# A Mamba-2 scan that carries its own output projection, with the state summed in PSUM

### What does this kernel compute?

```python
def _mamba2(x, ...):            # once forward, once on the flipped sequence
    z, xBC, dt = split(x @ W_in.T)
    xBC = silu(conv1d(xBC)); xs, Bm, Cm = split(xBC)
    def step(state, inp):       # 32 heads, state 64 x 128 each
        state = state * dA_t[:, :, None, None] + einsum(dt_t, B_t, x_t)
        return state, einsum('bhpn,bn->bhp', state, C_t)
    y = scan(step) + Dskip * xs
    return _rmsnorm(y * silu(z), norm_w) @ W_out.T
out = concatenate([y_fwd, y_bwd], -1) @ proj_W.T + proj_b
return residual + out
```

### What does the change do?

The order becomes projection 0, fold 0 with scan 0, projection 1, fold 1 with scan 1, experts. Within a scan:

- PE sums the new state: U gets Btok x xw and then the identity times the decayed state, which DVE now writes in bf16; ACT evicts U to the bf16 state. DVE's add is gone.
- PE sums the output of a block: DIAG gets the identity times OFF's scaled copy (bf16), eight products with a diagonal matrix of D (two 64-column matmuls per head in place of one), and the part within the chunk. DVE's add and GpSimd's two scalings are gone; xw is made by DVE in the projection stage, stored to DRAM and loaded with xs and z.
- yn is gone. PE transposes the block that was just gated, ACT evicts it, and PE multiplies it by the folded weights inside the scan (8 matmuls of 512 columns per block, 5 blocks late). DVE scales the projection by the norm's factor and adds it to the residual rows, which are loaded from DRAM and stored back per chunk and direction.
- The transposed results no longer go through DRAM. The loads for projection 0, projection 1 and the folds start in the stage ahead of their use, and the experts' first weights and tokens during scan 1. The bias of the projection is added in the experts' stage.

The diff, cut to its core:

```diff
-    ydram = [internal(f"ydram{d}", [D_INNER, T], BF16) for d in range(2)]
+    xw_dram = [internal(f"xw{d}", [NTT, 128, D_INNER], BF16) for d in range(2)]
...
+    def p_xw_dve(v, d, k):
...
+                v.tensor_tensor(
+                    bass.AP(xws[i % 3], 0, [[4 * 256, 128], [256, 4], [64, 4], [1, 64]]),
+                    bass.AP(stg[w % 4], 0, [[4 * 256, 128], [256, 4], [64, 4], [1, 64]]),
+                    bass.AP(wcol, q * 128 + (t // 2 - 1) * 4, [[512, 128], [32, 4], [1, 4], [0, 64]]),
+                    ALU.mult).then_inc(s_xwd, 1)
...
+    def out_pe(pe, d, j):
+
+        gc, q = d * 16 + j // 4, j % 4
+        h = q // 2
+        if q == 0:
+            pe.wait_ge(s_ytf, 4 * (gc + 1))
+        if q % 2 == 0 and gc:
+            pe.wait_ge(s_o, 2 * (gc - 1) + h + 1)
+        for f in range(q % 2 * 8, q % 2 * 8 + 8):
+            m = pe.matmul(pb[h][:], yTb[gc % 2][:, f * 128:(f + 1) * 128],
+                          wf[:, f * D + h * 512:f * D + (h + 1) * 512],
+                          start=(f == 0), stop=(f == 15))
...
     def ssd_block_pe(pe, d, g):
...
         if g + 1 < 64:
             decays_pe(pe, d, g + 1)
...
+            if g > 4:
+                pe.wait_ge(s_t1, d * 60 + g - 4)
...
             pe.wait_ge(s_su, n - 3)
...
+            pe.matmul(OFF[:], BC[1][:, kk * 128:(kk + 1) * 128], S16[:, cols],
                       start=True, stop=True).then_inc(s_off, 1)
+        if g >= 5:
+            out_pe(pe, d, g - 5)
         if n:
             pe.wait_ge(s_su, n)
-        pe.matmul(U[:], Btok[:], xwb[gc % 2][:, cols], start=True, stop=True).then_inc(s_u, 1)
+        i = pe.matmul(U[:], Btok[p][:], xwb[p][:, cols], start=True, stop=(ki == 0))
+        if ki:
+            pe.wait_ge(s_ts, d * 60 + g - 3)
+            i = pe.matmul(U[:], id16[:], tSb[(d * 60 + g - 4) % 2][:], start=False, stop=True)
+        i.then_inc(s_u, 1)
+        if g:
+            yt_pe(pe, d, g - 1)
         pe.wait_ge(s_gl, n + 1)
         if n:
-            pe.wait_ge(s_t2, n)
-        pe.matmul(DIAG[:], id16[:], xDb[gc % 2][:, b * 512:(b + 1) * 512],
-                  start=True, stop=False)
+            pe.wait_ge(s_yg, n)
+        if ki:
+            pe.wait_ge(s_t1, d * 60 + g - 3)
+            pe.matmul(DIAG[:], id16[:], t1b[(d * 60 + g - 4) % 2][:], start=True, stop=False,
+                      skip_group_check=True)
         for h in range(8):
             at = b * 512 + h * 64
+            pe.matmul(DIAG[:, h * 64:(h + 1) * 64],
+                      diagD[:, (b * 8 + h) * 128:(b * 8 + h + 1) * 128], xsb[p][:, at:at + 64],
+                      start=(ki == 0 and h == 0), stop=False, skip_group_check=True)
...
     def ssd_block_act(a, d, g):
         if g + 1 < 64:
             decays_act(a, d, g + 1)
+        if g:
+            yt_act(a, d, g - 1)
+        n, b = d * 64 + g, g % 4
+        a.wait_ge(s_u, n + 1)
+        a.activation(S16[:, b * 512:(b + 1) * 512], U[:], AF.Identity).then_inc(s_su, 1)
+        if g % 4 == 1 and g > 4:
             square_act(a, d, g // 4 - 1)
...
+    def out_dve(v, d, c, h):
...
+        v.scalar_tensor_tensor(xt[p][:, sl], pb[h][:], yrs[:, p:p + 1], xt[p][:, sl],
+                               ALU.mult, ALU.add).then_inc(s_o, 1)
...
     def ssd_block_dve(v, d, g):
...
         if ki:
-            v.wait_ge(s_su, n)
-            v.tensor_tensor(view(tSb), view(S16, b * 512, D_INNER), by_head(eend[d]), ALU.mult)
-            v.wait_ge(s_yg, n)
             v.wait_ge(s_off, d * 60 + g - 3)
-            v.tensor_tensor(view(t1b), view(OFF), by_head(ecum[d]), ALU.mult).then_inc(s_t1, 1)
...
+            v.wait_ge(s_dg, n - 1)
+            v.tensor_tensor(view(t1b[(d * 60 + g - 4) % 2]), view(OFF), by_head(ecum),
+                            ALU.mult).then_inc(s_t1, 1)
+            v.wait_ge(s_su, n - 3)
+            v.wait_ge(s_u, n - 1)
+            v.tensor_tensor(view(tSb[(d * 60 + g - 4) % 2]), view(S16, b * 512, D_INNER),
+                            by_head(eend), ALU.mult).then_inc(s_ts, 1)
         if g + 1 < 64:
             decays_dve(v, d, g + 1)
...
-            v.tensor_tensor(t1b[:], DIAG[:], t1b[:], ALU.add).then_inc(s_t2, 1)
-            v.wait_ge(s_u, n + 1)
...
-            v.tensor_tensor(S16[:, cols], tSb[:], U[:], ALU.add).then_inc(s_su, 1)
-            v.wait_ge(s_t2, n + 1)
-            v.tensor_tensor(ygb[p][:, cols], t1b[:], zsb[p][:, cols], ALU.mult).then_inc(s_yg, 1)
...
+        v.wait_ge(s_dg, n + 1)
+        v.tensor_tensor(ygb[p][:, cols], DIAG[:], zsb[p][:, cols], ALU.mult).then_inc(s_yg, 1)
+        if b == 2 and ki < 15:
+            setup_dve(v, d, ki + 1)
+        if b == 2 and ki:
+            out_dve(v, d, ki - 1, 0)
+        if b == 0 and ki >= 2:
+            out_dve(v, d, ki - 2, 1)
...
-            mamba_pe(pe, 0, None)
+            proj_pe(pe, 0)
             fence(pe, "pe", 5)
-            mamba_pe(pe, None, 0)
-            mamba_pe(pe, 1, None)
+            fold_pe(pe, 0)
+            scan_pe(pe, 0)
             fence(pe, "pe", 6)
-            mamba_pe(pe, None, 1)
+            proj_pe(pe, 1)
             fence(pe, "pe", 7)
-            out_pe(pe)
+            fold_pe(pe, 1)
+            scan_pe(pe, 1)
             fence(pe, "pe", 8)
```

More of the change, by code:

```diff
@@ L942, in build_program @@
     cbr = [R.tile(f"cbr_{i}", [96, 128], BF16) for i in range(4)]
[L943 to L948, removed]
+    R = Region(C_AT, LIMIT)
@@ L949, in build_program @@
+    pT = R.tile("pT", [128, NCH * D], BF16)
+    ring_at = R.at
+    wmb = [R.tile(f"woutm_{i}", [128, NCH * 128], BF16) for i in range(4)]
+    R2 = R.rest()
+    R = Region(C_AT, LIMIT)
+    yTb = [R.tile(f"yT_{i}", [128, D_INNER], BF16) for i in range(2)]
+    ygb = [R.tile(f"yg_{i}", [128, D_INNER], BF16) for i in range(2)]
+    xt = [R.tile(f"x_tile{i}", [128, D], F32) for i in range(2)]
+    R = Region(ring_at, ring_at + 8 * 1024)
     dt_a = R.tile("dt_a", [128, 512], F32)
     csp = R.tile("csp", [128, NTT * 96], BF16)
-    R = Region(XR_BASE, LIMIT)
@@ L952, in build_program @@
[L952 to L959, removed]
@@ L960, in build_program @@
-    Btok = R.tile("Btok", [128, 128], BF16)
-    t1b = R.tile("t1", [128, 512], F32)
-    tSb = R.tile("tS", [128, 512], F32)
+    R = R2.rest()
+    rawb = [R.tile(f"raw_{i}", [128, T + 3], BF16) for i in range(2)]
+    stg = [R.tile(f"xs_stage_{i}", [128, 4 * 256], BF16) for i in range(4)]
+    xws = [R.tile(f"xw_stage_{i}", [128, 4 * 256], BF16) for i in range(3)]
+    R = R2.rest()
+    S16 = R.tile("state16", [128, D_INNER], BF16)
+    sqb = R.tile("square", [128, D_INNER], BF16)
+    t1b = [R.tile(f"t1_{i}", [128, 512], BF16) for i in range(2)]
@@ L978, in build_program @@
     s_xst, XST0 = x_ld, 64
+    s_xwt = [S(f"s_xwt{i}") for i in range(3)]
+    s_xwd, s_wr = S("s_xwd"), S("s_wr")
     s_wdt, s_pad, s_ip, s_ipf, s_cv, s_cvo = (S("s_wdt"), S("s_pad"), S("s_ip"), S("s_ipf"),
@@ L1193, in p_stored_sp @@
             sp.wait_ge(s_xst[r], XST0 + 16 * 8 * (d + 1))
+        for r in range(3):
+            sp.wait_ge(s_xwt[r], 16 * ((32 * (d + 1) + 2 - r) // 3))
     def p_start_dve(v, d):
@@ L1198, in p_start_dve @@
         v.memset(rawb[1][:, lo:lo + 3], 0.0).then_inc(s_pad, 1)
+        v.tensor_tensor(bass.AP(diagD, 0, [[NHEADS * 128, 128], [128, NHEADS], [1, 128]]),
+                        bass.AP(id16, 0, [[128, 128], [0, NHEADS], [1, 128]]),
+                        bass.AP(dpar_sb[d], 64, [[3 * NHEADS, 128], [1, NHEADS], [0, 128]]),
+                        ALU.mult)
+    def p_xw_dve(v, d, k):
+        lo, hi = (NU(k - 1), NU(k)) if k else (0, 0)
+        for n in range(lo, hi):
+            if n >= 8 and n % 2:
+                (t, q), w = unit(d, n), n // 2 - 4
+                i = d * 32 + w
+                v.wait_ge(s_cvo, d * 72 + n + 1)
+                if w == 0:
+                    v.wait_ge(s_wr, d + 1)
+                if i >= 3:
+                    v.wait_ge(s_xwt[i % 3], 16 * (i // 3))
+                v.tensor_tensor(
[3 more added lines that the diff above has]
+                    ALU.mult).then_inc(s_xwd, 1)
     def heads(t, at, n=NTT):
@@ L1275, in build_program @@
[L1275 to L1285, removed]
+            a.activation(eend[:], eend[:], AF.Exp)
+            a.activation(wcol[:], wcol[:], AF.Exp).then_inc(s_wr, 1)
+    o_p, o_m, o_f, o_fe = S("o_p"), [S(f"o_m{i}") for i in range(4)], S("o_fold"), S("o_fold_ev")
@@ new lines, in fold_start_pool, with fold_pool @@
+    def fold_start_pool(g, d):
+        g.wait_ge(s_du, d * 7 + 7)
+        g.dma_start(bass.AP(pT, 0, [[NCH * D, 128], [D, 8], [1, D]]),
+                    bass.AP(projt[d].tensor, 0, [[D, 128], [128 * D, 8], [1, D]])
+                    ).then_inc(o_p, 16)
+        for f in range(4):
+            g.dma_start(wmb[f][:], woutm[d][f]).then_inc(o_m[f], 16)
+    def fold_pool(g, d):
+        for f in range(4, NINNER_CH):
+            g.wait_ge(o_f, 32 * d + 2 * (f - 3))
+            g.dma_start(wmb[f % 4][:], woutm[d][f]).then_inc(o_m[f % 4], 16)
```

(166 more changed lines are left out.)

475 lines of the change are left out of this document (137 added, 338 removed).

### What did one profiled run look like?

The page is one execution under the profiler, slowest core; times in us unless marked ns, Lnnn a source line. Parts: engine busy times, 40 slices in busy tenths (PEclk is TensorE's granted clock), DMA queues, the critical chain, the costliest instruction groups (busy, mean ns, idle before and its releaser), DMA issues.

```text
span 4052.1 us, 58115 instructions; the slowest of 8 cores (4002.3 to 4052.1 us)
## 1 busy us (share of the span) xinstructions
PE 3331.7 (82%) x20078; PEld 1669.3 (41%) x20402; DVE 1693.1 (42%) x2118; ACT 1549.1 (38%) x2787; POOL 733.7 (18%) x745
## 2 busy tenths in 40 slices
PE   4799999899996599844468996554599899999989
PEld 2233333344444255522234553333244455555534
DVE  4366656435557200089960004888331111111134
ACT  2688888230303233355554334555100032233210
POOL 1235200010103132133321113333110000000011
PEclk9899999999997799877769997767799999999999
DMA  9974900054443577522254762222655366666554
GB/s 181 171 95 70 102 9 11 14 86 76 63 80 119 102 154 151 125 62 64 63 111 78 143 127 66 63 63 63 136 135 165 125 221 234 234 234 234 194 181 143
DMA packets 292487, 480.96 MB, mean 119 GB/s; under 512 B 86000, under 2 KB 187888, under 8 KB 281840
## 3 DMA queue, kind: packets, MB, share of 16 engines
q0 software_dynamic: 80208, 267.05, 31.9%
q1 hardware_dynamic: 212000, 210.18, 17.3%
HBM read 493.82 MB, written 173.80 MB: 165 GB/s over the span
## 4 chain that ended last, share of the span: by engine, by line
PE 64%; DMA 9%; issue 8%; DVE 7%; ACT 7%; another core or an unknown queue 3%; DVEq 1%; POOL 1%; SPq 0%; ACTq 0%; POOLq 0%
PE pair L1868 8%; PE pair L1069 6%; PE pair L630 5%; PE pair L1703 5%; PE pair L616 5%; PE pair L1057 4%; PE pair L423 4%; PE pair L1882 3%; ACT L L1383 3%; PE pair L409 3%; PE pair L1900 3%; PE pair L1688 3%; DMA yg<-y_rows 3%; PE pair L384 2%
## 5 line engine op out<-in xcount | busy, mean ns | idle before, releaser
L541 ACT ACTIVATE Ebuf<-pair 128x1024 bf16<-128x1024 f32 x512 | 515.0, 1031 | 160.3 <-PE pair L411 159.5
L1868 PE MATMUL pair<-xgT,wset 128*128 128x384 bf16 x2304 | 394.7, 331 | 24.5 <-DVE geT L1993 23.2
L1993 DVE TENSOR_TENSOR geT<-silu,pair 128x384 bf16<-128x384 bf16 x144 | 78.6, 554 | 545.0 <-PE pair L1868 290.6
L423 PE MATMUL pair<-Ebuf,vnat 128*128 128x512 bf16 x980 | 297.0, 381 | 4.7 <-DVE cev L491 1.6
L1868 PEld LDWEIGHTS pair<-xgT,wset 128*128 128x128 bf16 x2304 | 225.8, 99 | 176.8 <-issue 36.1
L1383 ACT ACTIVATE L<-pair,lbias 128x128 bf16<-128x128 f32 x1024 | 280.0, 382 | 40.2 <-PE pair L1301 39.5
L1069 PE MATMUL pair<-xna,wxb 128*128 128x512 bf16 x1120 | 258.5, 387 | 11.3 <-ACT raw L1169 5.7
L1057 PE MATMUL pair<-wzb,xna 128*128 128x512 bf16 x976 | 240.6, 389 | 24.7 <-DMA wzb<-wz 21.3
L616 PE MATMUL pair<-xna,wfcb 128*128 128x512 bf16 x1003 | 223.2, 382 | 7.9 <-DMA wfcb<-wfc 6.1
L630 PE MATMUL pair<-ffn_h,wpjb 128*128 128x512 bf16 x1002 | 224.1, 379 | 4.9 <-ACT ffn_h L687 3.8
L1312 PE MATMUL pair<-id,yn 128*128 128x128 bf16 x512 | 64.1, 268 | 198.5 <-DVE yn L1461 191.9
(11 more groups left out here) (238 smaller groups left out, 5587.9 us busy)
## 6 DMA issues: line engine op xcount, KB each, us to landing
web<-we POOLq DMA_DIRECT2D x192, 256.0 KB, 18.2
wfcb<-wfc POOLq DMA_DIRECT2D x64, 256.0 KB, 3.5
wpjb<-wproj POOLq DMA_DIRECT2D x16, 1024.0 KB, 8.0
zs<-zst SPq DMA_DIRECT2D x128, 128.0 KB, 3.4
xs<-xs_stage SPq DMA_DIRECT2D x64, 256.0 KB, 7.6
xsb<-xs SPq DMA_DIRECT2D x32, 512.0 KB, 3.8
zsb<-zs SPq DMA_DIRECT2D x32, 512.0 KB, 4.7
ydram<-yT SPq DMA_DIRECT2D x32, 512.0 KB, 4.0
```

The source lines that it names most:

```text
L423: i = pe.matmul(bank[:], vnat[p % 2][:, lo:lo + 128], Ebuf[g % 4][:, par * 512:(par + 1) * 512], start=(kt == 0), stop=(kt == NTT - 1))
L541: a.activation(Ebuf[g % 4][:], SC[g % 2][:], AF.Exp, bias=-12.0, scale=0.125).then_inc(a_exp, 1)
L1868: i = pe.matmul(bank[:, 0:TS], ws_[w][:, at:at + 128], xgT[j % 2][:, dc * TS:(dc + 1) * TS], start=(dc == 0), stop=(dc == NCH - 1))
```

### What were the times without the change?

| what | value |
|---|---|
| timed runs, median of 3 | 4213.41 us (4076.22 to 4258.21) |
| the profiled execution's own time | 4053.64 us |
| its span on the slowest core | 4052.1 us |
| PE busy | 3331.7 us, 82% |
| DVE busy | 1693.1 us, 42% |
| ACT busy | 1549.1 us, 38% |
| POOL busy | 733.7 us, 18% |
| PE's share of the chain that ended last | 64% |

### What happened to the run time?

Change in run time: -8.3%.

The kernel became faster: the ratio of its time to that of the kernel before is 0.917 (95% interval 0.913 to 0.921). The median of its four runs is 3844.16 us (3733.14 to 3996.69), against 4144.81 us (4069.97 to 4258.21) before.

A forecast was written before the change was run, and what follows sets the result against it. The prediction took DVE to bound the old scan and PE the new one. Stages of 1180 us become 2 x (328 + 22) + 126 + 15 = 841, some 340 us less: 3780 us forecast, range 3650 to 3920.

The forecast's parts named there:

- a saving of some 340 us: Whole kernel: 1180 us of stages before become 841 us; off 4054 profiled or 4213 timed, giving 3715 to 3870 us.
- That the old scan was bound by DVE, and DVE stretched by GpSimd: Old scan: DVE busy 335.6 of 400 us, about 24.5 us per chunk, part of it stretched by GpSimd multiplies alongside.
- That the scan gets shorter because DVE is left with four operations per block and no GpSimd beside it: New scan: DVE's remaining operations, with two output additions and two casts per chunk, take some 13 us per chunk.
- That PE, with 18 us of work per chunk, becomes the bound of the scan: New scan: PE needs 9 us, plus 7 for projection, some 2 for identity and diagonal products; ACT needs 15.5 us.
- That a scan takes 328 us and 22 at its end: New scan: 328 us per scan plus 22 us at each end, counted twice in the sum.
- its 20.5 us per chunk: New scan: PE's 18 us per chunk plus waits on ACT and some stretches at the lower clock.
- That the projection stages stay as they are: Projections 0 and 1: no change in time expected; extra traffic of xw and residual rows should hide.
- the DMA share of the scan, 0.22: Scan: the DMA share given as reason why the extra traffic of xw and residual rows should hide.
- The new scans, folds and fences were estimated at 841 us: After: 2 x (328 + 22) for scans, 126 for both folds, 15 for fences and starts.
- the stages that they replace were taken as 1180 us: Before: two scans of 400 us, a gap of 30, the fold's 120 and the output projection's 230.

### Why was the prediction right in its number and wrong in two of its steps?

**The main cause.** Forecast were 3780 us and a saving of some 340 us; the ratio came out at 0.917 and the profiled spans 320.5 us apart. The largest part is the output projection: as a stage of its own it took 230.2 us, and inside the scan it takes nothing that can be measured. With 28 of its 32 matmuls per chunk left out, the scans took 331.3 and 331.8 us; with all of them 333.5 and 331.2. It runs wholly in time in which PE otherwise waits. The gap behind scan 1 before, in which PE waited 30.16 us for the fold's weights, went with it:

```profile
2890.16 5.02 PE L1688 MATMUL pair<-pT,woutm 128*128 128x512 bf16 x16 [30.16 <-DMA woutm<-woutm]
```

The second part is that the scans themselves fell from about 400 us to 332. Against both stand the two projection stages, which grew by 77 us together.

**That the old scan was bound by DVE, and DVE stretched by GpSimd: right, and more so than the sum used it.** With GpSimd's multiplies taken out of the old kernel alone, its scan fell from 399.8 to 313.9 us and the kernel to 0.954 of its time (0.944 to 0.964). That is more than the whole change saves in a scan. With the same multiplies put beside the new scan, it went from 333.5 to 363.1 us and from 331.2 to 357.2. GpSimd's two operations of about 4 us per chunk made DVE's yn take 3384 ns on average in place of 746, and GL (the product of the decays, L, with G) 1098 in place of 689, while additions that read PSUM kept their 0.68 us. The averages hide that only the operations that meet a GpSimd multiply are stretched: of 57 gatings (yg) in 360 us of the old scan 1 the six beside one took 2.9 us each, the other 51 took 0.68:

```profile
2528.31 4.06 POOL L1435 TENSOR_TENSOR xD<-xsb,dpar_sb 128x2048 bf16<-128x2048 bf16 x1
2529.42 0.67 DVE L1506 TENSOR_TENSOR state<-tS,pair 128x512 bf16<-128x512 f32 x1
2530.01 2.91 DVE L1508 TENSOR_TENSOR yg<-t,zsb 128x512 bf16<-128x512 f32 x1
```

The addition of the state, which reads PSUM (pair), took 0.67 us in the midst of the multiply; the gating behind it ended only at 2532.92 us, 0.55 us after the multiply's end.

The Trainium skill says in "SBUF — State Buffer", section "SBUF: two separate sides", that VectorE and GpSimd share a port pair as an exclusive lock: it is taken by a VectorE operation in a 2-port mode or, against a GpSimd operation that reads SBUF, by one with two SBUF inputs, and the loser blocks for the whole instruction. The trace agrees: of the tensor-tensor operations only those with two SBUF inputs were stretched, and yn took 4.11 us beside a GpSimd multiply of 4.05 and also ended 0.55 us after it.

**That the scan gets shorter because DVE is left with four operations per block and no GpSimd beside it: right for GpSimd's part, without effect for the two sums.** With the new state summed by DVE again the scans took 327.0 and 325.7 us, 6 us less each (ratio 0.911, 0.904 to 0.917). With both sums on DVE they took 332.4 us, the same as after the change. DVE was then busy for 79% of the scan instead of 60%. The part of the change that its name puts in front, PE's sum and ACT's eviction, did not bring the gain. That holds for a scan without GpSimd's multiplies; whether the two moves would have helped the old scan, with DVE as its bound, was not tried.

**That PE, with 18 us of work per chunk, becomes the bound of the scan: wrong.** The size of PE's work was right: when ACT's squares (the sum of squares for a chunk's norm) were left out, PE ran at 97% busy and a mean granted clock of 0.99, and scan 1 took 297.5 us, 18.6 us per chunk. But in the kernel as it is, taking 64.5 us of PE's work out of a window of 280 us changed the scan by some 2 us at most. What holds it goes through ACT: ACT's squares, 2.5 us of its work per chunk, are worth 27 us in scan 0 and 34 us in scan 1. It is not the amount of ACT's work that counts but its place: with the state's eviction taken from ACT, 4 x 0.6 us per chunk, and DVE adding instead, the scan was only 6 us shorter. The program and the waits show a ring, a circle of engines that wait for one another, in each engine's program order. ACT's timeline of scan 1 (start us, us, with the idle time ahead in brackets):

```profile
2676.51 0.59 ACT L1518 ACTIVATE state<-pair 128x512 bf16<-128x512 f32 x1
2676.99 1.91 ACT L1496 ACTIVATE square<-yg 128x2048 bf16<-128x2048 bf16 x1
2678.79 0.20 ACT L1496 ACTIVATION_READ_ACCUMULATOR square<-yg 128x1 f32 x1
2679.06 0.20 ACT L1498 ACTIVATE yrs<-yss 128x1 f32<-128x1 f32 x1
2679.33 0.20 ACT L1501 ACTIVATE yrs<-yrs 128x1 f32<-128x1 f32 x1
2679.47 2.17 ACT L1485 ACTIVATE L<-pair,lbias 128x128 bf16<-128x128 f32 x8
2681.48 0.65 ACT L1508 ACTIVATE yT<-pair 128x512 bf16<-128x512 f32 x1
2681.96 0.66 ACT L1518 ACTIVATE state<-pair 128x512 bf16<-128x512 f32 x1
2682.43 2.24 ACT L1485 ACTIVATE L<-pair,lbias 128x128 bf16<-128x128 f32 x8
2686.85 0.60 ACT L1508 ACTIVATE yT<-pair 128x512 bf16<-128x512 f32 x1 [2.17 <-PE pair L1400]
```

The square and what follows it hold ACT from 2676.99 to 2679.47. The exponentials (L) of the next block come that much later, DVE's product with them (GL) waits, behind it in DVE's order stand the gating (yg) and the decayed state (tS), and PE transposes the gated block only after those. Two blocks later ACT stands idle for 2.17 us for those transposes. The waits from 2640 to 2840 us say it engine by engine (total us, times, longest us):

```profile
ACT yT L1508 <- PE pair L1400: 48.5, 30, 3.7
DVE yg L1588 <- PE pair L1465: 34.7, 30, 2.8
DVE GL L1538 <- ACT L L1485: 33.9, 29, 3.0
```

The second link shows in the experiment too. From 2600 to 2800 us of scan 1, on the same core, GL waited for L like this with the squares (first line) and without them (second):

```profile
DVE GL L1538 <- ACT L L1485: 36.5, 31, 3.1
DVE GL L1543 <- ACT L L1485: 12.4, 32, 0.7
```

So an engine at 75% busy can be one that sets the pace. That the squares are on the path is shown by the scan without them; that each link of the ring is as told here is read from the order of the program and the waits.

**That a scan takes 328 us and 22 at its end: right in size.** Scans of 333.5 and 331.2 us with their ends stand against 350 forecast. The forecast reached it with another bound, and that its 20.5 us per chunk came so close is luck: the surplus over PE's 18 us went when ACT's squares were left out. The granted clock rose in the same edit, from 0.95 to 0.99, but the clock is not what held the scan: with most of the projection left out it was lower, 0.92, and the scan no longer.

**That the projection stages stay as they are: wrong, and the largest miss.** They went from 360.6 to 409.0 us and from 352.7 to 381.0, 77 us together. What grew is PE's idle time: in projection 0 from 31 to 74 us and in projection 1 from 25 to 52 us (medians of the cores), while its busy time hardly changed (331 and 335 us in projection 0). Behind the longest stall stand the transfer engines. The waits of projection 0 (1360 to 1750 us), then its window from 1560 us, with DMA busy all through:

```profile
ACT zst L1163 <- DMA zs<-zst: 55.2, 5, 32.2
...
PE pair L1086 <- ACT zst L1163: 32.1, 2, 29.1
DVE xw_stage L1242 <- DMA xw<-xw_stage: 29.9, 2, 20.5
```

```profile
core 5: us, PE busy (x) PEld busy (x) DVE busy (x) ACT busy (x) POOL busy (x), PEclk, DMA share, GB/s
1560.00:1590.00 30.00, 1.30 (x7) 0.39 (x4) 1.22 (x1) 0.29 (x1) 9.68 (x14) 0.59 1.02 187
```

The change stores xw there, 32 transfers of 256 KB per direction, and loads the fold's first weights in one burst at step 8; a store of z then took so long that ACT had no free stage buffer for 32 us. The prediction looked at the DMA share of the scan, 0.22, and not at that of the projection, where the new traffic goes: in the kernel before it was 0.73 already, with PE at work for 179.77 of 190 us:

```profile
core 0: us, PE busy (x) PEld busy (x) DVE busy (x) ACT busy (x) POOL busy (x), PEclk, DMA share, GB/s
1500.00:1690.00 190.00, 179.77 (x1304) 102.44 (x1326) 0.00 (x0) 70.75 (x119) 52.30 (x79) 0.99 0.73 150
```

With the fold's loads spread over eight steps the longest stall fell from 28 to 31 us to 14 to 20 us in projection 0 and from 21 to 24 us to 4 to 14 us in projection 1, and yet the stages took 398.9 and 370.8 us: 10 us each less, in projection 0 hardly outside the 401.5 to 410.9 us that other kernels with the same projection stage took. So the burst is shown to make up much of the long stall, but only a small part of the loss. The other 57 us or so were not split between the stores of xw and the rest of the traffic; that stays open.

The Trainium skill, in "DMA: Bandwidth & Descriptors", section "Issuing engines are not separate DMA queues", says that transfers started by ScalarE, SyncE or GpSimd all run on the same 16 DMA engines and interleave there. The trace agrees: behind GpSimd's burst a store of xw that SyncE issued between 1560 and 1590 us took 36.7 us to land, against a median of 5.4 over the kernel, and with GpSimd's loads spread PE's stall got shorter.

**Why the number held: in part by luck.** The new scans, folds and fences were estimated at 841 us and took 781 (the stage lengths include the fences), 60 us too high; the stages that they replace were taken as 1180 us and measured 1170; and the projections' 77 us were missing. The misses nearly cancel: 340 us forecast, 312 measured in these stages. The time itself was forecast between what followed from the profiled and from the timed runs: the four runs took 3733, 3737, 3951 and 3997 us, none of them near 3780, and their median of 3844 lies within the 3650 to 3920 us forecast.

### What carries over to other kernels?

Before moving arithmetic from a busy VectorE to another engine, look at its operations by shape for those whose mean is far over that of their neighbours and see what GpSimd does beside them: taking GpSimd's two multiplies per chunk away was worth 86 us per scan in the old kernel, and moving two sums from VectorE to PE nothing once they were gone. A scan whose engines wait for one another took in a matmul stage of 230 us for nothing that could be measured; whether the host stage's own bound is touched is shown by taking the guest out again, not by busy shares. When stores or loads are moved into another stage, read that stage's DMA share first: here 0.73 before the change, and 77 us lost.

### What was not expected of the hardware?

In these traces no operation of VectorE that reads PSUM is stretched by GpSimd: 688 ns beside GpSimd's multiplies for the gating that reads DIAG from PSUM, where the old gating of two SBUF tiles averaged 917 ns beside them and 682 without. The longest of the 13 such gatings that met a GpSimd multiply, in 300 us of scan 1, took 693 ns.

PE's mean granted clock (1.00 is 2.4 GHz, its upper level) was not the same at the same busy share. In the old scan without GpSimd it was 0.76 over 250 us with PE busy for 167.0 us of them (67%); in the new scan with most of the projection left out it was 0.92 over 280 us with PE busy for 187.3 (67%). So the new scan's near-full clock does not hang on the projection being inside it:

```profile
core 6: us, PE busy (x) PEld busy (x) DVE busy (x) ACT busy (x) POOL busy (x), PEclk, DMA share, GB/s
...
2450.00:2700.00 250.00, 167.03 (x1355) 98.67 (x1356) 213.35 (x360) 173.85 (x531) 0.00 (x0) 0.76 0.29 83
```

This row is scan 1 of the old kernel without GpSimd's multiplies; it also has DVE at 85% busy, the bound of that scan.
